# Eight plain products for the first two K pairs, and TensorE transposes for the probabilities of eight blocks

### What does this kernel compute?

```python
h = rmsnorm(layernorm(x), ln_w)                  # 8 x 128 x 512
q = h @ w_q.T; k = ctx @ w_k.T; v = ctx @ w_v.T  # 8 x 128 x 32 heads x 128
score = einsum("bqhd,bkhd->bhqk", q, k) + position_bias
p = softmax(where(mask, score, -inf)); p = where(mask, p, 0)
x = x + layernorm(x) + einsum("bhqk,bkhd->bqhd", p, v) @ w_out.T
y = layernorm(x)
w = softmax(einsum("bsed,bsed->bse", y @ Wq.T, y @ Wk.T) / sqrt(32))   # 8 experts
x = x + y @ W.T + b + einsum("bse,bser,eor->bso", w, y @ A.T, Bm)
```

### Which lines change?

The first two of the 16 K pairs are computed with eight products of loaded quarters, into all eight PSUM banks, and evacuated by eight copies. The first loads (weights of pair 0, one quarter of the context) come in two halves. One more K pair is placed ahead of the first V chunk, so that the stages behind it move by one unit. In the attention part the probabilities of blocks 0 to 2 and 59 to 63 are transposed by TensorE (four transposes into a PSUM bank) and copied to SBUF by ScalarE, instead of going over DRAM. The order of the last output products and of the first feed-forward steps is changed.

```diff
+HEAD_TURNS = 3
+TAIL_TURNS = BLOCKS - 5
+PLAIN = 2
+STREAM = [("K", 0, 0)]
 for _m in range(CHUNKS):
-    STREAM += [("K", 3 * _m + _i, 0) for _i in range(3)] + [("V", _m, _b) for _b in range(HALF)]
+    STREAM += [("K", 3 * _m + _i + 1, 0) for _i in range(3)] + [("V", _m, _b) for _b in range(HALF)]
...
+PLAIN_CELLS = ((0, 0), (0, 1), (1, 0), (1, 1), (0, 3), (0, 2), (1, 3), (1, 2))
...
         def wide_steps(n):
+            if n < 7:
+                return 0, {2: (1, 2, 6), 3: (5, 7, 4), 4: (3,)}.get(n, ())
+            if n < 7 * CHUNKS and n % 7 < 4:
+                return n // 7, ((1, 2), (6, 5), (7, 4), (3,))[n % 7]
+            return 0, ()
...
-            load_kraw(0)
-            for quarter, k, n in ((CB11, 0, 0), (CB21, 1, 0), (CB12, 0, 1), (CB22, 1, 1)):
-                sp.dma_start(c_quarter[:, quarter], ctx_t[n, k]).then_inc(c_in[quarter], 16)
+            for k in range(2):
+                sp.dma_start(kraw[:, 0, :, k, :], wqk[0][:, :, k, :]).then_inc(k0_in[k], 16)
+                sp.dma_start(c_quarter[:, CB11, k, :], ctx_t[0, 0, :, k, :]).then_inc(b0_in[k], 16)
+            sp.dma_start(c_quarter[:, CB21], ctx_t[0, 1]).then_inc(c_in[CB21], 16)
             load_kraw(1)
...
-                if s > 0:
+                if s > 0 and not by_pe(s - 1):
                     load_turned(s - 1)
...
+            plain_high_half(0)
+            plain_high_half(1)
+            quarter_high(B21, CB21)
+            copy(kw_hi[:, 1, 0:4], kraw[:, 1]).then_inc(k_raw_hi, 1)
...
+            for n, cell in PLAIN_CELLS[:4]:
+                plain_copy(n, cell)
+            raw_high(2)
+            sum_high(2)
+            for n, cell in PLAIN_CELLS[4:]:
+                plain_copy(n, cell)
...
+            def probs_out(s):
+                act.wait_ge(pt_done, pe_turns(s))
+                if s >= 2:
+                    act.wait_ge(pv_done, s - 1)
+                copy(probs_t[:, s % 2, :], turn_bank(s)[:, :]).then_inc(pt_copied, 1)
...
+            def plain_quarter(n, k, half):
+                t = ((B11, T4), (B21, B22))[k][half]
+                for row in range(2):
+                    a = ((0, 1), (3, 2))[row][k]
+                    for h in range(2):
+                        m = plain_passes(n, row, half, k, h, a, t, 0, 0)
+                    if k == 1:
+                        m.then_inc(plain_done, 1)
...
+            plain_quarter(0, 1, 0)
+            pe.wait_ge(k_raw_lo, 1)
+            plain_quarter(1, 0, 0)
+            plain_quarter(1, 1, 0)
+            pe.wait_ge(c_lo_done, 2)
+            plain_quarter(0, 0, 1)
+            pe.wait_ge(c_lo_done, 3)
+            plain_quarter(0, 1, 1)
+            plain_quarter(1, 0, 1)
+            plain_quarter(1, 1, 1)
...
+            def turn_probs(s):
+                pe.wait_ge(probs_ready, s + 1)
...
+                for i in range(HALF):
+                    m = pe.transpose(turn_bank(s)[:, P * i:P * (i + 1)], probs[:, s % 2, i, :], ident[:, :])
+                m.then_inc(pt_done, 1)
...
                 scores(s)
+                if s == 2:
+                    turn_probs(0)
                 if n < UNITS:
                     product(n, (1, 6, 7, 4)[j])
+                if s in (3, 4):
+                    turn_probs(s - 2)
                 if s >= LAG:
                     probs_v(s - LAG)
...
                 if s >= LAG + 2:
                     output(s - LAG - 2)
+                if s > TAIL_TURNS:
+                    turn_probs(s - 1)
...
             probs_v(BLOCKS - 3)
             output(BLOCKS - 5)
+            probs_v(BLOCKS - 2)
             output(BLOCKS - 4)
-            probs_v(BLOCKS - 2)
+            turn_probs(BLOCKS - 1)
             output(BLOCKS - 3)
+            probs_v(BLOCKS - 1)
+            pe.wait_ge(pt_copied, pe_turns(BLOCKS - 1))
             y_transposes(0)
+            output(BLOCKS - 2)
             y_transposes(1)
```

More of the change, by code:

```diff
@@ L45 @@
 CELLS = ((0, 0), (1, 0), (1, 1), (0, 1))
[L48 removed]
+PLAIN = 2
+STREAM = [("K", 0, 0)]
 for _m in range(CHUNKS):
[L50 to L51 removed]
+    STREAM += [("K", 3 * _m + _i + 1, 0) for _i in range(3)] + [("V", _m, _b) for _b in range(HALF)]
+STREAM += [("K", _w, 0) for _w in range(3 * CHUNKS + 1, G + 1)]
 Q0 = len(STREAM) - 1
@@ L244, in cell_free, with kraw_loads, by_pe, pe_turns @@
                 engine.wait_ge(scores_done, NB * (n - Q0 - 2) + cell + 1)
+        c_place = {1: 1, 2: 1, 3: 3, 6: 4, 5: 5, 7: 6, 4: 7}
         def x_steps(n):
-            return {28: (1, 2), 29: (6, 5), 30: (7, 4), 31: (3,)}.get(n, ())
+            return {29: (1, 2, 6), 30: (5, 7), 31: (4, 3)}.get(n, ())
+        def kraw_loads(w):
+            return 16 * ((w + 1) // 2 if w % 2 else w // 2)
         def wide_steps(n):
[L251 to L256, removed]
-        LAST_EARLY = PREPARED[Q0 + 1]
+            if n < 7:
[3 more added lines that the diff above has]
+            return 0, ()
+        LAST_EARLY = PREPARED[Q0 + 1]
+        def by_pe(s):
+            return s < HEAD_TURNS or s >= TAIL_TURNS
+        def pe_turns(s):
+            return s + 1 if s < HEAD_TURNS else HEAD_TURNS + s - TAIL_TURNS + 1
+        def room_turns(s):
+            return (s - HEAD_TURNS - (s - HEAD_TURNS) % 2) // 2 + 1
+        def turn_bank(s):
+            return ps_o[s % 2] if s < HEAD_TURNS else (ps[0], ps[2])[(s - TAIL_TURNS) % 2]
         block = ctx.enter_context(nc.Block())
@@ L281, in spill @@
                 row, half = CELLS[cell]
-                sp.wait_ge(cell_out[cell], n + 1)
+                if n < PLAIN:
+                    sp.wait_ge(plain_out, PLAIN_CELLS.index((n, cell)) + 1)
+                else:
+                    sp.wait_ge(cell_out[cell], upto(n))
                 if kind == "K":
@@ L302, in load_bias @@
                 sp.dma_start(bias_sb[:, g % 2], bias[g]).then_inc(bias_in[g % 2], 16)
-            load_kraw(0)
-            for quarter, k, n in ((CB11, 0, 0), (CB21, 1, 0), (CB12, 0, 1), (CB22, 1, 1)):
-                sp.dma_start(c_quarter[:, quarter], ctx_t[n, k]).then_inc(c_in[quarter], 16)
+            for k in range(2):
+                sp.dma_start(kraw[:, 0, :, k, :], wqk[0][:, :, k, :]).then_inc(k0_in[k], 16)
+                sp.dma_start(c_quarter[:, CB11, k, :], ctx_t[0, 0, :, k, :]).then_inc(b0_in[k], 16)
+            sp.dma_start(c_quarter[:, CB21], ctx_t[0, 1]).then_inc(c_in[CB21], 16)
             load_kraw(1)
+            sp.dma_start(c_quarter[:, CB12], ctx_t[1, 0]).then_inc(c_in[CB12], 16)
+            sp.dma_start(c_quarter[:, CB22], ctx_t[1, 1]).then_inc(c_in[CB22], 16)
+            load_kraw(2)
             load_vraw(0)
+            load_kraw(3)
             sp.dma_start(mask_raw, mask).then_inc(mask_in, 16)
             sp.dma_start(ln_sb[:, :], ln_w).then_inc(ln_in, 16)
[L311 to L314, removed]
+            for n, cell in PLAIN_CELLS[:6]:
+                spill(n, cell)
+            load_kraw(4)
+            for n, cell in PLAIN_CELLS[6:]:
+                spill(n, cell)
+            spill(PLAIN, 0)
+            for n in range(PLAIN, Q0):
                 if n + 1 in PREPARED:
@@ L318, in _ @@
                 spill(n, 1)
-                if n % 7 == 3 and n // 7 + 1 < CHUNKS:
+                if n % 7 == 4 and n // 7 + 1 < CHUNKS:
                     load_vraw(n // 7 + 1)
[L321 to L326, removed]
+                if n in (23, 24):
+                    half = n - 23
+                    sp.wait_ge(v_lo_done, 7 * (CHUNKS - 1) + (4, 7)[half])
+                    bs = slice(HALF * half, HALF * (half + 1))
+                    sp.dma_start(resid[:, bs, :], x[bs].rearrange("b p d -> p b d")).then_inc(x_in[half], 16)
+                if n < Q0 - 1:
                     spill(n + 1, 0)
@@ new lines, in sum_high, with plain_high_half @@
+                if w < 2 * PLAIN:
+                    act.wait_ge(plain_done, (6, 8)[w - PLAIN])
+                else:
+                    act.wait_ge(p_done[3], upto(UNIT_OF[w - 2]))
+                copy(kw_hi[:, w % 2, 3:7], ksum[:, :]).then_inc(k_sum_hi, 1)
+            def plain_high_half(k):
+                act.wait_ge(k0_in[k], 16)
+                copy(kw_hi[:, 0, 0:4, k, :], kraw[:, 0, :, k, :]).then_inc(k0_hi, 1)
+                act.wait_ge(b0_in[k], 16)
+                copy(c_hi[:, B11, k, :], c_quarter[:, CB11, k, :]).then_inc(b0_hi, 1)
@@ new lines, in plain_copy, with quarter_high, c_sum_high @@
+            def plain_copy(n, cell):
+                act.wait_ge(plain_done, PLAIN_CELLS.index((n, cell)) + 1)
+                copy(stage[:, n, cell], plain_bank(n, cell)[:, :]).then_inc(plain_out, 1)
+            def quarter_high(t, quarter):
+                act.wait_ge(c_in[quarter], 16)
+                copy(c_hi[:, t], c_quarter[:, quarter]).then_inc(c_hi_done, 1)
+            def c_sum_high(t):
+                act.wait_ge(c_summed, t - T1 + 1)
+                copy(c_hi[:, t], wide_sum[:, t - T1]).then_inc(c_hi_done, 1)
@@ L589, in _ @@
[L589 to L592, removed]
+            plain_high_half(0)
```

(165 more changed lines are left out.)

225 lines of the change are left out of this document (102 added, 123 removed).

### What did one profiled run look like?

One profiled execution on the slowest core, in us unless ns is written; L12 is line 12 of the kernel. 1 busy time (PEld: TensorE's weight loads), 2 busy tenths in 40 slices (PEclk: granted clock), 3 DMA queues, 4 the chain that ended last, 5 costly groups with the idle time before them and its releaser, 6 DMA issues.

```text
span 864.8 us, 12660 instructions
## 1 busy us (share of the span) xinstructions
PE 825.8 (95%) x4192; PEld 698.4 (81%) x4192; DVE 595.9 (69%) x994; ACT 387.1 (45%) x952; POOL 260.4 (30%) x239
## 2 busy tenths in 40 slices
PE   5599999999999999889999999999999999988998
PEld 3488888888888877778888888888888888876897
DVE  6854833843754768787877777767877777787664
ACT  4443532542542565654455454454455454552121
POOL 0000000000000000665555556555555555342121
PEclk9799999999999999999999999999999999999999
DMA  7226536546546443776666666666656665761011
GB/s 286 96 106 209 163 132 206 158 148 195 158 146 208 133 153 134 241 235 205 200 178 182 204 201 190 185 206 201 204 177 183 203 178 167 257 197 50 13 37 49
DMA packets 123039, 146.46 MB, mean 169 GB/s; under 512 B 10976, under 2 KB 78688, under 8 KB 122848
## 3 DMA queue, kind: packets, MB, share of 16 engines
q1 hardware_dynamic: 122976, 145.67, 53.6%
HBM read 93.19 MB, written 52.43 MB: 168 GB/s over the span
## 4 chain that ended last, share of the span: by engine, by line
PE 56%; DVE 3%; issue 1%; ACT 0%; ACTq 0%; DVEq 0%
PE ps L1168 7%; PE ps L1170 7%; PE ps L1169 7%; PE ps L1150 6%; PE ps L1139 6%; PE ps L1089 6%; PE ps L1091 6%; PE ps L1090 6%; PE ps L1212 1%; PE ps L1210 1%; PE ps L1211 1%; PE ps L1249 1%; PE ps L1248 1%; PE ps L1247 1%; DVE resid L936 1%
## 5 line engine op out<-in xcount | busy, mean ns | idle before, releaser
L500 ACT ACTIVATE part<-ps 128x512 f32<-128x512 f32 x144 | 85.9, 597 | 299.7 <-PE ps L1091 299.7
L408 POOL TENSOR_TENSOR probs<-probs,row_scale 128x512 f32<-128x512 f32 x64 | 66.7, 1042 | 192.6 <-DVE row_scale L952 192.5
L1089 PE MATMUL ps<-c_hi,kw_hi 128*128 128x512 f32 x224 | 90.8, 405 | 21.8 <-DVE kw_lo L694 9.4
L1168 PE MATMUL ps<-wo_hi,at_hi 128*128 128x512 f32 x256 | 103.1, 403 | 0.0
L1170 PE MATMUL ps<-wo_hi,at_lo 128*128 128x512 f32 x256 | 100.4, 392 | 0.0
L631 ACT ACTIVATE probs<-probs,neg_max 128x128 f32<-128x128 f32 x256 | 99.2, 391 | 1.9 <-DVE neg_max L924 1.9
L408 POOL TENSOR_TENSOR inv_root<-variances,minus_half 128x1 f32<-128x1 f32 (+1 forms) x10 | 8.2, 820 | 304.5 <-DVE variances L761 280.3
L1169 PE MATMUL ps<-wo_lo,at_hi 128*128 128x512 f32 x256 | 99.9, 390 | 0.0
L885 DVE TENSOR_TENSOR resid<-ps,resid 128x512 f32<-128x512 f32 x128 | 85.0, 685 | 21.1 <-PE ps L1170 21.1
L1089 PE MATMUL ps<-wide_hi,kw_hi 128*128 128x512 f32 x224 | 96.7, 432 | 0.7 <-ACT part L500 0.7
L408 POOL TENSOR_TENSOR bias_mask<-room,mask_neg 128x512 f32<-128x512 f32 x64 | 74.5, 1164 | 62.3 <-DMA room<-bias 62.3
(11 more groups left out here) (118 smaller groups left out, 1661.6 us busy)
## 6 DMA issues: line engine op xcount, KB each, us to landing
kraw<-wqk SPq DMA_DIRECT2D x32, 512.0 KB, 3.8
k_room<-stage SPq DMA_DIRECT2D x64, 256.0 KB, 2.0
v_room<-stage SPq DMA_DIRECT2D x64, 256.0 KB, 2.5
room<-k_room SPq DMA_DIRECT2D x64, 256.0 KB, 2.9
room<-v_room SPq DMA_DIRECT2D x64, 256.0 KB, 3.6
turn_room<-blocks_t SPq DMA_DIRECT2D x256, 64.0 KB, 1.8
probs_t<-turn_room SPq DMA_DIRECT2D x64, 256.0 KB, 3.9
room<-wv SPq DMA_DIRECT2D x16, 512.0 KB, 6.4
```

The lines of the kernel that those rows point to most:

```text
L408: return nc.gpsimd.tensor_tensor(o, a, b, op)
L500: return nc.scalar.activation(o, i, ACT.Copy)
L1089: pe.matmul(o, lh, rh, start=first and h == 0, stop=False, skip_group_check=True)
L1168: pe.matmul(ps_o[i][:, :], ah, wh, start=(h == 0), stop=False)
```

### How fast was the old version?

| | |
|---|---|
| time, three runs | 868.01, 870.37, 4327.51 us, median 870.37 us |
| the profiled execution | 866.45 us, span 864.8 us |
| TensorE busy | 825.8 us, 95% of the span, 4192 matmuls |
| VectorE, ScalarE, GpSimd busy | 595.9, 387.1, 260.4 us |
| chain that ended last | TensorE 56%, VectorE 3% of the span |
| mean granted TensorE clock | 0.992 |

### What did the forecast say?

TensorE was taken as not fed where the change acts; 13.6 us gained at the start and 1 to 2 us in the attention part, against 868 to 870 us, gave 854 us, range 849 to 861 us in 8 cases of 10.

### Faster or slower?

Faster: a run takes 2.7% less time than it did.

The changed kernel takes 845.88 us (median of 4 runs, 844.87 to 846.77) against 869.52 us for the kernel before, measured beside it: ratio 0.9734, 95% interval 0.9716 to 0.9752. It is faster by 2.5 to 2.8%. The 869.52 us is a median of four that holds the 4327.51 us; the ratio leaves that run out, and the median of the other three is 868.67 us. The profiled spans are 843.1 us and 864.8 us, 21.7 us apart; the spans of the changed kernel go from 843.1 to 845.0 us, those of the kernel before, in 13 more executions, from 864.0 to 867.9 us.

The account below looks back on a forecast made before the run.

Parts of the forecast that it names:

- the start: First 50 us: 26.3 us lost before, 12.7 us after with 2.7 us of extra matmuls, so a gain of 13.6 us.
- the attention part: Turns by TensorE and ScalarE remove some 5 us of waits and add 3.6 us of transposes: gain 1 to 2 us.
- That TensorE starves for the sums at the start: First 50 us: TensorE is not fed; plain products need only loaded quarters, so VectorE's sums run beneath them.
- The rival that the high and low parts of V's weights merely overloaded VectorE and ScalarE: Start, stated for a follow-up: order alone gives first scores by 340 us, span 855 us or less; no chance given.
- That the clock would not fall again: At the start: no fall of the clock expected, since the long gap is gone; before, granted clock 0.78.
- 26.3 us: First 50 us of the kernel before: about 105 matmuls worth 23.7 us, so 26.3 us of TensorE time lost.
- 5.5 ahead of the first matmul: Start of the changed kernel: halved first loads let TensorE begin at an estimated 5.5 us, against 9 us before.
- the slow start: After the first matmul: TensorE again starts slowly, costing 3 us as between 9 and 15 us before.
- 1.5 for waits: Start of the changed kernel: an allowance of 1.5 us for TensorE's waits.
- The extra 12 matmuls: First two K pairs: 96 matmuls instead of 84, at 0.226 us each, 2.7 us more.
- The waits removed: Attention part: of 4.9 us for low halves, 3.4 us without releaser and small waits around, some 5 us go.
- the eight sets of transposes: Attention part: eight added sets of four transposes, 0.45 us each by estimate, 3.6 us.
- The ways to a slower kernel: Start: copies delay ScalarE and VectorE, clock falls, first turns wait for softmax: 874 us; slower by over 2% 0.03.

### Why was the prediction right in its direction and too small?

The forecast was 854 us, 849 to 861 us, with 0.61 on a change within 2%; measured 845.88 us, below the range and faster by 2.7%. The direction and the place were right, the size was not: 15.1 us were summed up, the profiled spans differ by 21.7 us. Three terms failed: the start (13.6 us summed up, 16.0 us measured), the order of the units (nothing, 1.4 us) and the attention part (1 to 2 us, 4.3 us). The main cause of the measured gain is the start: with plain products of loaded quarters for the first two K pairs, TensorE no longer waits for VectorE's sums, nor does its clock fall behind those waits. It is worth 16.0 us by the last transpose of x (304.5 against 288.5 us). With the new start and order alone and the attention part as before, the transposes of x began 14.6 us earlier (275.5 against 290.1 us), the first scores 16.0 us earlier (333.7 against 349.7 us), and the kernel took 0.9818 of the time before (0.9793 to 0.9844). With the order of the units alone the transposes began 0.8 us earlier, and loading the first tiles whole cost at most 0.8 us, so the rest is the plain products; no run has them alone.

**That TensorE starves for the sums at the start.** Right. The timeline of TensorE in the kernel before shows the waits, and what the matmuls behind them cost (start, duration, operation, wait ahead):

```profile
23.43 0.47 PE L1089 MATMUL ps<-c_hi,kw_hi 128*128 128x512 f32 x1 [2.50 <-issue]
...
29.94 0.76 PE L1089 MATMUL ps<-c_hi,kw_hi 128*128 128x512 f32 x1 [4.88 <-issue]
30.50 0.63 PE L1090 MATMUL ps<-c_lo,kw_hi 128*128 128x512 f32 x1
30.92 0.63 PE L1091 MATMUL ps<-c_hi,kw_lo 128*128 128x512 f32 x1
...
35.49 0.79 PE L1089 MATMUL ps<-c_hi,kw_hi 128*128 128x512 f32 x1 [2.65 <-DVE stage L738]
```

Six matmuls between gaps of 4.88 and 2.65 us, each 0.43 us behind the last instead of 0.23. The first two gaps show no releaser, but each ends as VectorE ends the low part of a sum of context quarters (22.11 + 1.22 and 28.62 + 1.22 us):

```profile
22.11 1.22 DVE L694 TENSOR_TENSOR c_lo<-resid,c_hi 128x1024 fp32r<-128x1024 f32 x1
28.62 1.22 DVE L694 TENSOR_TENSOR c_lo<-resid,c_hi 128x1024 fp32r<-128x1024 f32 x1
32.35 1.22 DVE L773 TENSOR_TENSOR resid<-room 128x1024 f32<-128x1024 f32 x1
33.61 1.22 DVE L773 TENSOR_TENSOR resid<-resid,room 128x1024 f32<-128x1024 f32 x1
34.75 0.68 DVE L738 TENSOR_TENSOR stage<-ps,part 128x512 f32<-128x512 f32 x1
```

The third gap is of another kind: it ends with VectorE's copy out of PSUM, which stood behind two sums of V's weights (from 32.35 to 34.75 us). By estimate they hold it up for 2.4 us, nearly all of the 2.65 us. The rival that the high and low parts of V's weights merely overloaded VectorE and ScalarE fell: with only the order of the units changed, which puts these off, the kernel took 0.9991 of the time before (0.9979 to 1.0003) and TensorE was busy 2.60 of the 10 us from 20 to 30 us. That kernel still makes V's two sums at the old place, and the 2.65 us gap stayed; for this gap the rival holds, as far as the rows go, and no run tested it.

**That the clock would not fall again.** Right for the start in the profiled execution, and it was in the sum. A window of the kernel before, and two of the changed kernel:

```profile
28.68:38.92 10.24, 6.33 (x14) 4.57 (x15) 9.42 (x13) 2.88 (x5) 0.00 (x0) 0.50 0.14 51
```

```profile
5.50:10.84 5.34, 5.31 (x12) 3.57 (x12) 3.10 (x4) 3.29 (x4) 0.00 (x0) 1.00 1.00 392
10.84:50.00 39.16, 39.16 (x173) 32.32 (x173) 31.97 (x37) 22.57 (x32) 0.00 (x0) 1.00 0.55 209
```

At the lower level (1.2 GHz, granted 0.50) 14 matmuls cost 14 x 0.20 = 2.8 us too much. In the changed kernel the first 12 matmuls also run 0.43 us apart, though the clock column reads 1.00 there, and from 10.84 us on it is 39.16 / 173 = 0.226 us each without a gap. The Trainium skill, page "TensorE: Matmul & The Clock Gate", section "Back-to-back issue gap", gives for an isolated matmul N / 1.2 ns while cold and N / 2.4 + 2.5 ns while warm, 427 and 216 ns for 512 columns. By that rule the trace agrees while cold and is 5% longer while warm. The same section puts a stream of weight loads and matmuls of 512 columns at some 131 ns each; here such a stream takes 226 ns, and the measurement decides.

**The size of the start: 13.6 us summed up, 16.0 us measured.** This is the first step that failed. Up to the first transpose of x the kernel before issues 1158 matmuls and the changed one 1170; at the 0.2267 us of a steady unit (9.52 us for 42) they are worth 262.5 and 265.2 us. So 290.1 - 262.5 = 27.6 us were lost, where I had summed up 26.3 us by cutting at 50 us and so left out the small losses behind that. The changed kernel loses 274.1 - 265.2 = 8.9 us, where I had 10 us (5.5 ahead of the first matmul, 3 for the slow start, 1.5 for waits). The first matmul at 5.5 us was right (5.53). The first 12 matmuls took from 5.53 to 11.02 us, 5.5 us where 12 x 0.2267 = 2.7 us would do, so the slow start costs 2.8 us, near the 3 us. Of the 1.5 us of waits only some 0.6 us came in this execution; with the new start alone the first matmul came 0.5 us later and a wait of 0.8 us was there. The extra 12 matmuls cost 12 x 0.2267 = 2.7 us, as summed up. 27.6 - 8.9 - 2.7 = 16.0 us.

**The order of the units was left out of the sum.** Between the transposes of x and the first scores another 17.4 - 16.0 = 1.4 us are gained. The run with the order alone shows the same 1.4 us there (0.8 us earlier at the transposes, 2.2 us at the scores): the kernel before waits 1.7 us for a copy of ScalarE in one of the last K units, and this wait is gone.

**The attention part: 1 to 2 us expected, 4.3 us measured.** The term that missed by most. At the head the three turns gain 0.4 us, as good as nothing: the wait for the probabilities over DRAM (1.7 us) is gone, that for low halves stays at 2.0 us of 2.7, and twelve transposes are added. At the tail the turns gain 4.0 us. With the turns alone and the old start, the stretch from the scores of block 58 to the end took 118.4 us, as in the changed kernel, against 122.4 us before, and the whole kernel 0.9945 of the time (0.9928 to 0.9962). The transposes cost what I had estimated. The rows of one block in the changed kernel:

```profile
752.48 0.60 PE L1292 MATMUL ps<-ident,probs 128*128 128x128 f32 x4
752.91 1.06 PE L1261 MATMUL ps<-room,stage 128*128 128x128 f32 x8
```

0.43 us for four, so 2.15 us for the five blocks of the tail. But TensorE's idle time there fell by 4.25 us (11.25 to 7.00), and its busy time rose by only 0.26 us, since the half clock behind the 3.38 us wait was gone as well: the other 1.9 us of busy time. The waits removed came to 6.0 us (4.25 us here, 1.8 us at the head) instead of 5, the eight sets of transposes cost 3.4 us instead of 3.6, and the fall of the clock behind the wait, 1.9 us, was in no term: I had counted the waits and not what follows them. These are profiled executions. By the medians the turns and the new order gained 5.1 us with the old start and 6.8 us with the new one, where 1.4 us of the profiled difference is the first matmul and the wait behind it; the rest of the spread is not settled.

**The ways to a slower kernel** (plain copies and probability copies holding up ScalarE and VectorE, first turns waiting for the softmax) did not come: no wait for a plain copy, a probability copy or a softmax stands in TensorE's list of waits, and the waits for low halves fell from 4.9 to 4.4 us. With the new start, no block turned by TensorE, and three loads of feed-forward weights moved behind that of the turned probabilities, the load of those probabilities landed after 4.7 us instead of 6.4 us and the long wait was 0.9 us instead of 3.9 us, but the stretch from block 58 on took 122.1 us: the order in the queue accounts for most of that wait, others follow it, and only the kernels with turns by TensorE took 118.4 us. The share of the new order of the last steps is not settled.

### What carries over to other kernels?

A scheme that saves TensorE work by sums of operands pays only while the sums are ready; at the start, where nothing is, two pairs of plain products cost 2.7 us more work, and the 10.0 us of gaps and the half clock behind them (2.8 us) did not come back. Where the main engine has almost no slack behind the start, count each microsecond of a gap there in full (the 16.0 us gained by the transposes of x were all still there at the end), and add to each gap the matmuls that run at half clock behind it. When an order is fixed in the program, look at the two ends of the pipeline for the transfers that the steady state hides.

### What did the runs show of the hardware that I had not expected?

One wait can cost well over its length: with the new start alone, a gap of 3.90 us came with 6.8 us at a granted clock of 0.50, in which TensorE was busy 5.56 us with 17 matmuls. Half of that, 2.8 us, is lost by estimate on top of the gap. In the kernel before a gap of 3.38 us came with 3.4 us at 0.50.

Equal waits were followed by falls of different length. With only the order of the units changed the gaps at the start were 2.51, 4.88 and 2.65 us, as in the kernel before (2.50, 4.88, 2.65 us). In the kernel before the clock then stood at 0.50 for 10.24 us on end; with the order changed it stood there for two stretches of 3.41 us:

```profile
29.32:32.73 3.41, 2.85 (x6) 1.82 (x6) 3.38 (x7) 0.00 (x0) 0.00 (x0) 0.50 0.00 0
36.14:39.55 3.41, 3.41 (x10) 2.61 (x9) 1.73 (x3) 1.06 (x1) 0.00 (x0) 0.50 0.47 175
```

The clock thus accounts for much of the spread of single executions: with the new start alone, spans of 851.0 to 852.0 us had a mean granted clock of 0.994 and one of 848.0 us had 0.998.

The clock column reads 1.00 during the first matmuls of both kernels, while they run 0.43 us apart. At the very start the distance of the matmuls tells the level, and the column does not.
